# Neighbourhood attention: score tiles of one head and four strips, from 32x32 matmuls

## The chip, the cores and the metric

The kernel runs on all eight cores of a Trainium2 chip. Each core has a matrix engine (TensorE, PE, with its weight loads shown as PEld), a vector engine (VectorE, DVE), a scalar engine (ScalarE, ACT), a general one (GpSimd, POOL) and SyncE (SP), which issues DMAs here. The metric is the time of the slowest core in microseconds. SBUF and PSUM have 128 partitions; PSUM has eight banks of 512 floats per partition.

## The reference

Two images of 128 channels, 64x64 positions. Layer 0 normalises and applies neighbourhood attention with a 7x7 window, four heads of 32 channels and a relative position bias, then a projection and small dense products with norms and residuals; layer 1 is linear attention and a mixture of eight experts. What matters here:

```python
qkv = (x @ qkv_w.T + qkv_b).reshape(Bb, Hh, Ww, 3, HEADS, DH).transpose(3, 0, 4, 1, 2, 5)
q = qkv[0] * DH ** (-0.5)
attn = jnp.einsum('bnhwd,bnhwijd->bnhwij', q, Kw)      # Kw: the 7x7 keys around each position
attn = attn + rpb[:, bih, biw][None]
attn = jax.nn.softmax(attn.reshape(Bb, HEADS, Hh, Ww, k * k), -1)
out = jnp.einsum('bnhwij,bnhwijd->bnhwd', attn, Vw)
return out @ proj_w.T + proj_b
```

## The kernel before

Every core computes layer 0 of its whole image and then its share of layer 1. The attention stage is the second block of the program. The image is cut into 8 bands (NBLK) of 8 rows, a band into 8 strips (STRIPS) of 8 columns, and a strip of a band into two tiles t of 4x8 = 32 positions (NQ). The 32 queries of a tile look at a frame of 10x14 = 140 keys (NK) that holds all their windows; what lies outside a position's window gets a bias so large that its exponential is zero.

The unit of work is a pair g = 8m + s (band m, strip s), 64 in all. For each pair:

- scores(g), PE, L1026: two matmuls (t = 0, 1) into bank SP[g % 3]. The stationary operand is Q with 128 columns, four heads by 32 queries, laid out block-diagonally (Q is cleared once, and each head's values fill only that head's 32 partitions), the moving operand is KEY with all 128 channels. A tile of scores therefore holds four heads of one strip in its 128 partitions.
- score(g), DVE, L912: adds the bias table tab and takes the minimum (two instructions, each with the read of the accumulator smin); exps(g), ACT, L977; recip(g), DVE, L920; normalise into the zeroed frame FR, POOL, L869.
- turn(g), PE, L1037: four transposes of FR into bank PP[g % 2]; store_pt(g): copies PP to PT, on ACT for three pairs of four, on DVE for one (L900).
- weigh(g), PE, L1052: 8 matmuls (two chunks c of keys by four heads h), values V stationary with 32 columns, PT moving with 64 columns, into the band's bank OP[m % 2]; each head has its own column group of PE (`tile_position=(0, h * DH)`).
- store_attn(m), ACT, L984, after a band.

The order on each engine is written out by hand. In step g, PE issues scores(g+5), turn(g) and weigh(g-2); DVE issues recip(g+2), score(g+4) and, if it is DVE's, store_pt(g-1); ACT exps(g+3) and store_pt(g-1). scores(g) waits until DVE has read pair g-3, turn(g) until the copy of pair g-2 out of the same bank PP is done. Between them, at fixed strips s, stand the steps of the rest of the layer: on PE project (s = 3) and project_w1 (s = 5) of the band before and queries of the band after next (s = 7), which share one bank QP; on DVE the statistics (sample, L149, and gather, L157) at s = 3, 4 and 5, and first_residual (L212) at s = 6. queries(m+2) waits for first_residual of band m-1, which reads QP. Q of the next band is stored by DVE in four instructions, one per head (store_q, L336), spread over three steps.

Before the stage SP builds the bias table with DMAs (L466 to L485): rpb goes into a table of column biases in DRAM, from there into tdram, and from there in three loads into tab; DVE negates tab at the end (L735), since the scores are kept negated. SP then issues the stores of V to DRAM (L372), and in the stage the loads of V by strip (L310).

Of the kernel before, what the change touches and what calls it, by code (L numbers as in the profile page):

```python
# [7 lines left out]
F32 = mybir.dt.float32  # L8
I32 = mybir.dt.int32
BF16 = mybir.dt.bfloat16  # L10
ALU = mybir.AluOpType
# [30 lines left out]
FAR = -1.0e30  # L42
DEEP = 5
SCORE_BANKS = 3

LEAD = dict(scores=5, score=4, exps=3, recip=2)
# [22 lines left out]
def build(nc, x, xt, kept, prep, rows, rpb, laT, expw, rw, rb, expb, own, out):  # L69
    ctx = ExitStack()  # L70
    with ctx:
# [120 lines left out]
        def project(pe, bank, m):  # L192

            pe.wait_ge(attn_stored, m + 1)
            wait(pe, q_ready, HEADS * min(m + 3, NBLK))
# [93 lines left out]
        Q = sb(attn_mem, "Q", [P, 2, 2 * STRIPS, HEADS, NQ])  # L289
        tab = sb(attn_mem, "tab", [P, 3, 3, NK])  # L290
# [89 lines left out]
        with ExitStack() as mem:  # L380
# [5 lines left out]
            far = sb(mem, "far", [P, 3 * NK])  # L386
            bvc = sb(mem, "bvc", [P, 1])
# [35 lines left out]
            tdram = nc.dram_tensor("bias_table", [3, 3, HEADS, QR, QC, NK], F32, kind="Internal").ap()  # L423
# [4 lines left out]
            pool_set, table_steps, table_neg = sem("pool_set"), sem("table_steps"), sem("table_neg")  # L428
            FAR_OUT, COLUMNS_OUT, TABLE_OUT = 16, 16 * (4 + 3 * QC), 16 * (4 + 3 * QC + 3 * QR)
            TABLE_IN = TABLE_OUT + 16 * 3  # L430
# [14 lines left out]
            def _(sp):  # L445
# [15 lines left out]
                sp.wait_ge(table_steps, FAR_OUT)  # L461
                for cc, c0 in enumerate((0, QC, W - QC)):
                    for qc in range(QC):
# [3 lines left out]
                                     rpb[:, :, idx:idx + K]).then_inc(table_steps, 16)  # L467
                    part = slice(cc * 3 * NK, (cc + 1) * 3 * NK)
                    sp.dma_start(tdram.rearrange("r c h a b k -> (r c h a b k)").rearrange("(p n) -> p n", p=P)[:, part],
# [5 lines left out]
                for rc, r0 in enumerate((0, QR, H - QR)):  # L475
                    for qr in range(QR):
                        start = min(max(r0 + qr - R, 0), H - K)
                        at, idx = start - (r0 - R), start - (r0 + qr) + K - 1
                        sp.dma_start(tdram[rc, :, :, qr, :, at * KC:(at + K) * KC].rearrange("c h q n -> (c h) q n"),
# [4 lines left out]
                for cc in range(3):  # L484
                    sp.dma_start(tab[:, cc, :, :], tdram[:, cc].rearrange("r h a b k -> (h a b) r k")).then_inc(table_steps, 16)  # L485
# [5 lines left out]
            def _(pool):  # L491
# [13 lines left out]
                nc.gpsimd.memset(Q[:], 0.0).then_inc(pool_set, 1)  # L505
# [34 lines left out]
            def _(act):  # L540
                act.dma_start(prep_in[:], prep).then_inc(prep_ready, 16)
                act.dma_start(row[:], rows).then_inc(small_in, 16)
# [34 lines left out]
                act.wait_ge(prep_ready, 16)  # L577
                nc.scalar.activation(W2[:], w123_in[:, 1, :], ACT.Copy, scale=vec[:, VI["g3"]:VI["g3"] + 1]).then_inc(w_scaled, 1)
                act.wait_ge(pool_set, 13)
# [17 lines left out]
            def _(dve):  # L597
                dve.wait_ge(kept_in, 16)
                dve.wait_ge(prep_ready, 16)
# [9 lines left out]
                gain(WV[:], wqkv_in[:, 2, :], "g1")  # L609

# [119 lines left out]
                dve.wait_ge(pool_set, 13)  # L730
                for h in range(HEADS):
                    store_q(dve, PREP[0], 0, h)

                dve.wait_ge(table_steps, TABLE_IN)
                nc.vector.tensor_scalar(tab[:], tab[:], -1.0, None, ALU.mult).then_inc(table_neg, 1)  # L735

            @block.tensor
            def _(pe):
                mm = nc.tensor.matmul
                pe.wait_ge(kept_in, 16)  # L740
                pe.wait_ge(prep_ready, 16)
# [52 lines left out]
        with ExitStack() as mem:  # L794
# [9 lines left out]
            PT = sb(mem, "PT", [CHK, DEEP, 2, 2, P])  # L804
            SP = [ps(mem, f"SP{i}") for i in range(SCORE_BANKS)]
            PP = [ps(mem, f"PP{i}") for i in range(2)]
            OP = [ps(mem, f"OP{i}") for i in range(2)]
            QP = ps(mem, "QP")
            PROJECTED, PROJECTED_W1 = SP[(PAIRS - 3) % SCORE_BANKS], SP[(PAIRS - 2) % SCORE_BANKS]
# [43 lines left out]
            def tiles(m, s):  # L853

                rc = [0 if i == 0 else 2 if i == H // QR - 1 else 1 for i in (2 * m, 2 * m + 1)]
# [953 lines left out]
```

## Time and profile before

| | before |
|---|---|
| median of 3 runs | 293.65 us (293.18 to 293.91) |
| the profiled execution: span | 291.9 us (slowest core; cores 289.6 to 291.9) |
| PE busy | 249.2 us (85%), 2409 records |
| DVE busy | 213.6 us (73%) |
| ACT busy | 175.3 us (60%) |
| POOL busy | 154.3 us (53%) |
| score matmuls L1026 | 256 records, 46.0 us |
| turns L1037 | 256 records, 38.8 us |
| weighing L1052 | 1024 records, 27.4 us |
| Q stores L336 | 28 records, 20.9 us on DVE |

The profiled execution's own time is its span of 291.9 us; the median of the timed runs is 1.7 us above it. The attention stage runs from about 57 to 186 us. An fp32 matmul leaves two records in the trace, and records of PE overlap, so one's length is not its cost in the stream: the cost is the distance from a block's start to the next block's start. PEld is the loading of the stationary operand. The granted clock is a share of full speed, where 1.00 is 2.4 GHz and 0.50 is 1.2 GHz. A row of time gives the start in us, the length in us, engine, line, operation, tiles and the number of merged instructions, and in brackets how long the engine had been idle before and for whom.

### The profile page before, as it was taken

Reading aid. Unit: us, or ns where it says so; the run is one execution under the profiler, and the core shown is the slowest. Engines: PE = TensorE matmul, PEld = TensorE weight load, DVE = VectorE, ACT = ScalarE, POOL = GpSimd, SP = SyncE. Lnnn points to the kernel's source line nnn. Section 1 sums busy time; section 2 is a strip of 40 time slices with the busy share of each in tenths; the row PEclk is TensorE's granted clock in tenths of the full one; section 3 lists DMA queues with packets and bytes.
Section 4 is the critical chain, followed back from the end, with each engine's and each line's share of the span. In section 5 each row is a group of like instructions: output and inputs, shape, how many; then the busy total and the mean of one; then the engine's idle time right before and its main releaser. Section 6 shows DMA issues by size and latency. Waiting matters only on the chain. (4 is left out here: it accounts for less than half of the span.)

```text
span 291.9 us, 7651 instructions; the slowest of 8 cores (289.6 to 291.9 us)
## 1 busy us (share of the span) xinstructions
PE 249.2 (85%) x2409; PEld 192.2 (66%) x2409; DVE 213.6 (73%) x1035; ACT 175.3 (60%) x519; POOL 154.3 (53%) x196
## 2 busy tenths in 40 slices
PE   0357699896999999999999999895999976998984
PEld 0342477576878787878787878583978774764431
DVE  0569978765395969788887877678587774395895
ACT  0201598685685766758585986484688663615454
POOL 9027966785446575665656595257445550011363
PEclk9999599997999999999999999997799999799998
DMA  6944324923323225100000000000000000000002
GB/s 147 287 119 131 104 42 119 279 80 89 102 82 86 82 83 136 28 2 4 0 4 2 3 3 2 0 2 1 3 0 1 2 0 0 2 1 0 2 1 72
DMA packets 21099, 15.37 MB, mean 53 GB/s; under 512 B 4115, under 2 KB 19652, under 8 KB 21060
## 3 DMA queue, kind: packets, MB, share of 16 engines
q1 hardware_dynamic: 20912, 14.43, 18.8%
q10 hardware_dynamic: 148, 0.46, 0.4%
q8 instruction: 20, 0.33, 0.4%
q14 instruction: 19, 0.16, 0.2%
HBM read 11.06 MB, written 4.31 MB: 53 GB/s over the span
## 5 line engine op out<-in xcount | busy, mean ns | idle before, releaser
L977 ACT ACTIVATE E<-S,smin 128x140 f32<-128x140 f32 x128 | 51.3, 403 | 26.3 <-DVE smin L912 25.8
L168 POOL TENSOR_TENSOR rs<-ve,halfneg 128x4 f32<-128x4 f32 x32 | 33.0, 1031 | 50.4 <-DVE ve L160 50.1
L869 POOL TENSOR_TENSOR FR<-E,erec 128x280 f32<-128x280 f32 x64 | 41.1, 654 | 24.7 <-DVE erec L920 23.1
L1026 PE MATMUL SP<-KEY,Q 128*128 128x140 f32 x256 | 46.0, 303 | 5.5 <-DVE Q L336 4.2
L1026 PEld LDWEIGHTS SP<-KEY,Q 128*128 128x128 f32 x256 | 35.0, 190 | 11.8 <-DVE Q L336 5.3
L1037 PE MATMUL PP<-keep,FR 128*112 128x128 f32 x256 | 38.8, 274 | 0.1
L912 DVE CUSTOM_DVE_ANT_0 S<-SP,tab 128x140 f32<-128x140 f32 x128 | 32.9, 294 | 8.2 <-PE SP L1026 7.7
L900 ACT ACTIVATE PT<-PP 112x512 f32<-112x512 f32 x48 | 28.0, 584 | 6.9 <-PE PP L1037 6.6
L1037 PEld LDWEIGHTS PP<-keep,FR 128*112 128x112 f32 x256 | 30.4, 134 | 0.4 <-issue 0.3
L336 DVE TENSOR_SCALAR Q<-QP,bq 32x512 f32<-32x512 f32 x28 | 20.9, 747 | 10.6 <-PE QP L327 9.9
L1052 PE MATMUL OP<-PT,V 112*32 112x64 f32 x1024 | 27.4, 225 | 0.2 <-DVE PT L900 0.2
L1052 PEld LDWEIGHTS OP<-PT,V 112*32 112x32 f32 x1024 | 17.2, 109 | 12.5 <-issue 11.8
L977 ACT ACTIVATION_READ_ACCUMULATOR E<-S,smin 128x1 f32 x128 | 24.2, 189 | 0.0
L236 ACT ACTIVATE att<-rT,nb,rs 128x128 f32<-128x128 f32 x32 | 13.7, 483 | 0.0
L1410 POOL TENSOR_TENSOR rs<-ve,halfneg 128x4 f32<-128x4 f32 x2 | 2.0, 1010 | 21.1 <-DVE ve L1530 21.1
L920 DVE RECIPROCAL erec<-esum 128x2 f32<-128x2 f32 x64 | 10.1, 158 | 4.2 <-ACT E L977 3.6
L1416 POOL TENSOR_TENSOR half<-prod 128x256 f32<-128x256 f32 x8 | 5.8, 727 | 13.8 <-ACT prod L1454 13.8
L533 POOL TENSOR_TENSOR trs<-tve,halfneg 128x4 f32<-128x4 f32 x8 | 9.2, 1148 | 7.2 <-DVE tve L697 7.1
L361 PEld LDWEIGHTS VP<-WV,Y 128*112 128x112 f32 x72 | 9.7, 191 | 4.1 <-issue 3.4
L567 ACT ACTIVATE yn<-rT,tnb,trs 128x128 f32<-128x128 f32 x16 | 7.0, 483 | 8.8 <-DVE tnb L704 8.8
L523 POOL TENSOR_TENSOR rT<-xT,wide_rows 128x512 f32<-128x512 f32 x8 | 11.2, 1411 | 1.3 <-ACT wide_rows L583 1.3
L157 DVE BATCH_NORM_AGGREGATE mvs<-bn 128x2 f32<-128x6 f32 x128 | 11.7, 154 | 0.0
(305 smaller groups left out, 607.9 us busy)
## 6 DMA issues: line engine op xcount, KB each, us to landing
V<-values SPq DMA_DIRECT2D x72, 56.0 KB
att<-in_x SPq DMA_DIRECT2D x4, 512.0 KB, 11.1
xT<-in_xt SPq DMA_DIRECT2D x4, 512.0 KB, 8.6
values<-vtok SPq DMA_DIRECT2D x9, 224.0 KB, 3.4
bias_table<-far SPq DMA_DIRECT2D x3, 210.0 KB
tab<-bias_table SPq DMA_DIRECT2D x3, 210.0 KB
EW<-in_expw SPq DMA_DIRECT2D x1, 512.0 KB
out<-oT SPq DMA_DIRECT2D x4, 128.0 KB, 1.8
```

The costliest lines, as they stand in the source:

```text
L157: inc(nc.vector.bn_aggr(mvs[k][:, d, t, :], bn[k][:, d, t, :]), f"mv{k}")
L168: inc(nc.gpsimd.tensor_tensor(rs[k][:, m, :], ve[k][:, m % 2, :], halfneg[:], ALU.pow), f"rs{k}")
L236: inc(nc.scalar.activation(xn[:, m % 2, tile(t)], rT[:, m, tile(t)], ACT.Identity, bias=nb[3][:, m, t:t + 1], scale=rs[3][:, m, t:t + 1]), ...
L336: nc.vector.tensor_scalar(Q[hs, m % 2, :, h, :], bank[hs, :].rearrange("p (t q) -> p t q", q=NQ), bq[hs, :], None, ALU.add).then_inc(q_rea ...
L523: nc.gpsimd.tensor_tensor(tiled(rT[:, m, :]), tiled(xT[:, m, :]), wide_row("scale"), ALU.mult).then_inc(xs_ready, 1)
L869: nc.gpsimd.tensor_tensor(frames[:, g % DEEP], E[:, g % DEEP], erec[:, g % DEEP, :].unsqueeze(2).broadcast_to([P, 2, NK]), ALU.mult).then_ ...
L900: ins = nc.scalar.activation(dst, src, ACT.Copy) if on_act(g) else nc.vector.tensor_copy(dst, src)
L912: nc.vector.tensor_tensor_reduce(S[:, g % DEEP, t, :], SP[g % SCORE_BANKS][:, t * NK:(t + 1) * NK], tab[:, cc, rc[t], :], 1.0, 3.0e38, ALU ...
L977: nc.scalar.activation(E[:, g % DEEP, t, :], S[:, g % DEEP, t, :], ACT.Exp, bias=smin[:, g % DEEP, t:t + 1], scale=-1.0, accum_out=esum[:, ...
L1026: ins = mm(SP[g % SCORE_BANKS][:, t * NK:(t + 1) * NK], Q[:, m % 2, t * STRIPS + s].rearrange("p h q -> p (h q)"), KEY[:, r0:r0 + KR, s * ...
L1037: ins = nc.tensor.transpose(PP[g % 2][0:CHK, at:at + P], FR[:, g % DEEP, (2 * t + c) * CHK:(2 * t + c + 1) * CHK], ident)
L1052: ins = mm(OP[m % 2][hs, 2 * NQ * s:2 * NQ * (s + 1)], V[:, m + c, s, hs], PT[:, g % DEEP, c, :, hs], start=c == 0, stop=c == 1, tile_posi ...
```

## The change

Score tiles hold four strips of one head instead of four heads of one strip. Four pairs g = 4n to 4n+3 now are the four heads of one half band (strips 0 to 3 or 4 to 7). Their scores come from 32 matmuls of 32x32 (two t, four strips j, four heads h), with each head's 32 channels as rows of PE and each strip's 32 queries as columns (`tile_position=(h * DH, j * NQ)`), head h into its own bank SP[h], all issued in one batch. Q is no longer block-diagonal: it is stored by one instruction for all heads and needs no clearing. Weighing is issued once per half band, for four strips and four heads (32 matmuls), and waits for the copies of all four pairs; PT has eight buffers; one bank OP serves all bands, since the freed bank is the fourth SP. The copies of PT alternate between ACT (even g) and DVE (odd g). The table tab is arranged by half band and head and loaded in eight pieces; rpb is negated in SBUF at the start of the program, instead of tab before the stage.

```diff
-        def store_q(dve, bank, m, h):
-
-            hs = slice(h * DH, (h + 1) * DH)
+        def store_q(dve, bank, m):
+
             dve.wait_ge(q_made, m + 1)
-            nc.vector.tensor_scalar(Q[hs, m % 2, :, h, :], bank[hs, :].rearrange("p (t q) -> p t q", q=NQ),
-                                    bq[hs, :], None, ALU.add).then_inc(q_ready, 1)
+            nc.vector.tensor_scalar(Q[:, m % 2], bank[:].rearrange("p (t q) -> p t q", q=NQ),
+                                    bq[:], None, ALU.add).then_inc(q_ready, 1)
...
+                sp.wait_ge(rpb_negated, 1)
...
-                for cc in range(3):
-                    sp.dma_start(tab[:, cc, :, :], tdram[:, cc].rearrange("r h a b k -> (h a b) r k")).then_inc(table_steps, 16)
+                for s in range(STRIPS):
+                    cc = 0 if s == 0 else 2 if s == STRIPS - 1 else 1
+                    sp.dma_start(tab[s % HALF * NQ:(s % HALF + 1) * NQ, s // HALF].rearrange("p h r k -> p (h r) k"),
+                                 tdram[cc].rearrange("h r a b k -> (a b) (h r) k")).then_inc(table_steps, 16)
...
-                nc.gpsimd.memset(Q[:], 0.0).then_inc(pool_set, 1)
...
-                nc.vector.tensor_scalar(tab[:], tab[:], -1.0, None, ALU.mult).then_inc(table_neg, 1)
...
             def on_act(g):
 
-                return g % 4 != 3
+                return g % 2 == 0
 
             def store_pt(eng, g):
                 if 0 <= g < PAIRS:
                     wait(eng, p_turned, g + 1)
-                    wait(eng, pv_done, g - DEEP + 1)
+                    wait(eng, pv_done, (g - PTS) // HEADS + 1)
...
                 for g in range(PAIRS):
                     m, s = pair(g)
                     recip(g + LEAD["recip"])
                     score(g + LEAD["score"])
+                    if s == 0 and 1 <= m < NBLK - 1:
+                        wait(dve, s_made, STRIPS * m)
+                        store_q(dve, QP, m + 1)
                     if not on_act(g - LAG["pt"]):
                         store_pt(dve, g - LAG["pt"])
...
                 def scores(g):
+
                     if g < PAIRS:
-                        m, s = pair(g)
-                        wait(pe, q_ready, HEADS * (m + 1))
+                        m = g // STRIPS
+                        wait(pe, q_ready, m + 1)
                         if m >= NBLK - 2:
                             pe.wait_ge(k_stored, NBLK)
-                        wait(pe, scored, 2 * (g - SCORE_BANKS + 1))
+                        wait(pe, scored, 2 * g)
                         for t in range(2):
                             r0 = BROWS * m + QR * t
-                            ins = mm(SP[g % SCORE_BANKS][:, t * NK:(t + 1) * NK],
-                                     Q[:, m % 2, t * STRIPS + s].rearrange("p h q -> p (h q)"),
-                                     KEY[:, r0:r0 + KR, s * QC:s * QC + KC], start=True, stop=True)
-                        ins.then_inc(s_made, 1)
+                            for j, s in enumerate(strips_of(g)):
+                                for h in range(HEADS):
+                                    hs = slice(h * DH, (h + 1) * DH)
+                                    ins = mm(SP[h][j * NQ:(j + 1) * NQ, t * NK:(t + 1) * NK], Q[hs, m % 2, t * STRIPS + s, :],
+                                             KEY[hs, r0:r0 + KR, s * QC:s * QC + KC], start=True, stop=True,
+                                             tile_position=(h * DH, j * NQ))
+                                    if t == 1 and j == HALF - 1:
+                                        ins.then_inc(s_made, 1)
...
-                def weigh(g):
-                    if g >= 0:
-                        m, s = pair(g)
-                        wait(pe, pt_ready[g % 2], g // 2 + 1)
+                def weigh(n):
+
+                    m = n // 2
+                    for i in range(2):
+                        pe.wait_ge(pt_ready[i], 2 * (n + 1))
+                    if n % 2 == 0:
+                        wait(pe, attn_stored, m)
+                    for j, s in enumerate(strips_of(HEADS * n)):
                         pe.wait_ge(v_in[s], 16 * (m + 2))
...
-                for g in range(LEAD["scores"]):
-                    if g == SCORE_BANKS:
-
-                        queries(pe, QP, 1)
-                        keys(pe, OP[1], NBLK - 1)
-                    scores(g)
+                scores(0)
+                queries(pe, QP, 1)
+                pe.wait_ge(q_ready, 2)
+                keys(pe, QP, NBLK - 1)
                 for g in range(PAIRS):
                     m, s = pair(g)
-                    scores(g + LEAD["scores"])
+                    if g % HEADS == 0:
+                        scores(g + LEAD["scores"])
                     turn(g)
...
-                    weigh(g - LAG["weigh"])
+                    if g % HEADS == LAG["weigh"] - 1 and g >= HEADS:
+                        weigh(g // HEADS - 1)
```

How the instructions stand on the engines. PE's program before, in the second half of a band: scores of a later pair, turn of this one, weighing of an earlier one, and between them the product with W1 (WPZ) and the queries (WQ):

```order
L1026 MATMUL SP<-KEY,Q 128x140 x2
L1037 MATMUL PP<-keep,FR 112x128 x4
L1052 MATMUL OP<-PT,V 32x64 x8
L1026 MATMUL SP<-KEY,Q 128x140 x2
L1037 MATMUL PP<-keep,FR 112x128 x4
L1052 MATMUL OP<-PT,V 32x64 x8
L177 MATMUL QP<-bias,ones 128x512
L183 MATMUL QP<-WPZ,att 128x128 x4
L1026 MATMUL SP<-KEY,Q 128x140 x2
L1037 MATMUL PP<-keep,FR 112x128 x4
L1052 MATMUL OP<-PT,V 32x64 x8
L1026 MATMUL SP<-KEY,Q 128x140 x2
L1037 MATMUL PP<-keep,FR 112x128 x4
L327 MATMUL QP<-Y,WQ 128x256 x2
L1052 MATMUL OP<-PT,V 32x64 x8
```

PE's program after, the same half band: one batch of scores, two turns, one weighing, the product with W1, two turns, the queries:

```order
L1032 MATMUL SP<-KEY,Q 32x140 x32
L1044 MATMUL PP<-keep,FR 112x128 x8
L1060 MATMUL OP<-PT,V 32x64 x32
L178 MATMUL QP<-bias,ones 128x512
L184 MATMUL QP<-WPZ,att 128x128 x4
L1044 MATMUL PP<-keep,FR 112x128 x8
L328 MATMUL QP<-Y,WQ 128x256 x2
L1032 MATMUL SP<-KEY,Q 32x140 x32
```

The 4 x 2 score matmuls of a half band have moved together ahead of its first turn, and the 4 x 8 of the weighing behind its second.

DVE's program before, around strips 7 and 0 (the rows of the accumulator are those with smin alone): a residual, scores, and the four stores of Q spread over the steps:

```order
L212 SCALAR_TENSOR_TENSOR rT<-QP,rs,rT 128x128 x4
L920 RECIPROCAL erec<-esum 128x2
L912 ISA S,smin<-SP,tab 128x140
L912 ISA smin 128x1
L912 ISA S,smin<-SP,tab 128x140
L912 ISA smin 128x1
L336 TENSOR_SCALAR Q<-QP,bq 32x16x32
L920 RECIPROCAL erec<-esum 128x2
L912 ISA S,smin<-SP,tab 128x140
L912 ISA smin 128x1
L912 ISA S,smin<-SP,tab 128x140
L912 ISA smin 128x1
```

DVE's program after, at the first strip of a band: the score that needs the new batch, then the one store of Q, then the copy of PT:

```order
L926 RECIPROCAL erec<-esum 128x2
L917 ISA S,smin<-SP,tab 128x140
L917 ISA smin 128x1
L917 ISA S,smin<-SP,tab 128x140
L917 ISA smin 128x1
L336 TENSOR_SCALAR Q<-QP,bq 128x512
L906 COPY PT<-PP 112x512
L926 RECIPROCAL erec<-esum 128x2
```

The one store of Q now stands behind the first score of a band and ahead of the copy of PT that the next turn but one needs; before, the copy stood ahead of the second of the four.

## Rows read from the trace of the kernel before

**Rows 1.** Busy time of each engine (its instructions), granted clock, 80 to 180 us
```profile
80.00:180.00 100.00, 98.06 (x1428) 80.78 (x1427) 81.08 (x451) 72.90 (x265) 62.27 (x80) 1.00 0.15 38
```

**Rows 2.** Who PE waited for, 55 to 185 us: total, times, longest
```profile
PE SP L1026 <- DVE Q L336: 4.2, 7, 2.2
```

**Rows 3.** PE in order of time: start, length, line, tiles, records
```profile
119.82 0.39 PE L177 MATMUL QP<-bias,ones 96*128 96x512 bf16 x1
...
120.94 0.65 PE L1026 MATMUL SP<-KEY,Q 128*128 128x140 f32 x4
121.43 0.60 PE L1037 MATMUL PP<-keep,FR 128*112 128x128 f32 x4
121.96 0.43 PE L1052 MATMUL OP<-PT,V 112*32 112x64 f32 x16
122.32 0.76 PE L1026 MATMUL SP<-KEY,Q 128*128 128x140 f32 x4
122.91 0.60 PE L1037 MATMUL PP<-keep,FR 128*112 128x128 f32 x4
123.35 1.16 PE L327 MATMUL QP<-Y,WQ 128*128 128x256 f32 x4
...
124.80 0.75 PE L1026 MATMUL SP<-KEY,Q 128*128 128x140 f32 x4
...
132.22 0.65 PE L1026 MATMUL SP<-KEY,Q 128*128 128x140 f32 x4
...
140.05 0.75 PE L1026 MATMUL SP<-KEY,Q 128*128 128x140 f32 x4
```

**Rows 4.** PE's records on tile OP in flight, in slices of 0.02 us
```profile
121.96:121.98 0.02, 0.02 (x4) 0.02 (x4) 0.00 (x0) 1.00 0.00 0
...
122.04:122.06 0.02, 0.02 (x8) 0.02 (x12) 0.00 (x0) 1.00 0.00 0
...
122.16:122.18 0.02, 0.02 (x16) 0.02 (x6) 0.00 (x0) 1.00 0.00 0
```

**Rows 5.** DVE in order of time
```profile
55.05 1.25 DVE L735 TENSOR_SCALAR tab<-tab 128x1260 f32<-128x1260 f32 x1
...
67.14 0.76 DVE L336 TENSOR_SCALAR Q<-QP,bq 32x512 f32<-32x512 f32 x1
...
121.20 1.13 DVE L212 SCALAR_TENSOR_TENSOR rT<-QP,rs,rT 128x128 f32<-128x128 f32 x4 [0.87 <-PE QP L183]
...
132.04 0.68 DVE L900 COPY PT<-PP 112x512 f32<-112x512 f32 x1
132.65 0.88 DVE L149 BATCH_NORM_STATS2 bn<-QP 128x6 f32<-128x128 f32 x4
133.44 0.15 DVE L920 RECIPROCAL erec<-esum 128x2 f32<-128x2 f32 x1
133.51 0.28 DVE L912 CUSTOM_DVE_ANT_0 S<-SP,tab 128x140 f32<-128x140 f32 x1
...
133.94 0.37 DVE L157 BATCH_NORM_AGGREGATE mvs<-bn 128x2 f32<-128x6 f32 x4
...
134.92 0.17 DVE L920 RECIPROCAL erec<-esum 128x2 f32<-128x2 f32 x1
```

**Rows 6.** PE in order of time, band 0
```profile
67.96 1.30 PE L1026 MATMUL SP<-KEY,Q 128*128 128x140 f32 x4 [2.22 <-DVE Q L336]
```

**Rows 7.** POOL in order of time, before the stage
```profile
18.91 0.56 POOL L515 TENSOR_TENSOR gn_scale<-gvar,halfneg 128x1 f32<-128x1 f32 x1 [11.18 <-DVE gvar L642]
```

**Rows 8.** SP's DMA issues in order of time, before and into the stage
```profile
47.98 1.46 SPq L485 DMA_DIRECT2D tab<-bias_table  x3
49.48 6.52 SPq L372 DMA_DIRECT2D values<-vtok  x8
56.65 14.84 SPq L310 DMA_DIRECT2D V<-values  x20
```

**Rows 9.** Busy time and granted clock, 68 to 71 us
```profile
68.00:71.00 3.00, 3.00 (x14) 2.98 (x15) 1.40 (x7) 0.42 (x3) 0.86 (x3) 0.50 0.28 78
```

More of the change, by code:

```diff
@@ L41 @@
 OWN = NBLK // SHARES
-FAR = -1.0e30
+FAR = 1.0e30
 DEEP = 5
-SCORE_BANKS = 3
-LEAD = dict(scores=5, score=4, exps=3, recip=2)
+HALF = STRIPS // 2
+PTS = 2 * HEADS
+LEAD = dict(scores=HEADS, score=4, exps=3, recip=2)
 LAG = dict(pt=1, weigh=2)
@@ L194, in project @@
             pe.wait_ge(attn_stored, m + 1)
-            wait(pe, q_ready, HEADS * min(m + 3, NBLK))
+            wait(pe, q_ready, min(m + 3, NBLK))
             done(pe, "x1_ready", m - 1)
@@ L728, in _ @@
                         rest(REST_AT[k])
-                dve.wait_ge(pool_set, 13)
-                for h in range(HEADS):
-                    store_q(dve, PREP[0], 0, h)
+                dve.wait_ge(pool_set, SET_ALL)
+                store_q(dve, PREP[0], 0)
                 dve.wait_ge(table_steps, TABLE_IN)
-                nc.vector.tensor_scalar(tab[:], tab[:], -1.0, None, ALU.mult).then_inc(table_neg, 1)
             @block.tensor
@@ L803, in build @@
             frames = FR[:, :, KC:].rearrange("p s (t n) -> p s t n", n=skip)[:, :, :, 0:NK]
-            PT = sb(mem, "PT", [CHK, DEEP, 2, 2, P])
-            SP = [ps(mem, f"SP{i}") for i in range(SCORE_BANKS)]
+            PT = sb(mem, "PT", [CHK, PTS, 2, 2, P])
+            SP = [ps(mem, f"SP{h}") for h in range(HEADS)]
             PP = [ps(mem, f"PP{i}") for i in range(2)]
-            OP = [ps(mem, f"OP{i}") for i in range(2)]
+            OP = ps(mem, "OP")
             QP = ps(mem, "QP")
-            PROJECTED, PROJECTED_W1 = SP[(PAIRS - 3) % SCORE_BANKS], SP[(PAIRS - 2) % SCORE_BANKS]
+            PROJECTED, PROJECTED_W1 = SP[0], SP[1]
             BEFORE = [(3, 5, 6, 7)] * (NBLK - 1) + [(0, 1, 2, 4)]
@@ L851, in pair, with strips_of, row_class @@
                 return divmod(g, STRIPS)
-            def tiles(m, s):
-                rc = [0 if i == 0 else 2 if i == H // QR - 1 else 1 for i in (2 * m, 2 * m + 1)]
-                return rc, 0 if s == 0 else 2 if s == STRIPS - 1 else 1
+            def strips_of(g):
+                return range(HALF * (g // HEADS % 2), HALF * (g // HEADS % 2 + 1))
+            def row_class(m, t):
+                return 0 if 2 * m + t == 0 else 2 if 2 * m + t == H // QR - 1 else 1
             @block.gpsimd
@@ L906, in score @@
                     if g < PAIRS:
-                        m, s = pair(g)
-                        rc, cc = tiles(m, s)
+                        m, h = g // STRIPS, g % HEADS
                         wait(dve, s_made, g + 1)
@@ L953, in _ @@
                         offset(dve, 3, m - 2)
-                    if m == 0:
-                        for h in range(s, min(s + 1, HEADS)):
-                            store_q(dve, QP, 1, h)
-                    if s == 7 and m + 2 < NBLK:
-                        wait(dve, s_made, STRIPS * (m + 1))
-                        store_q(dve, QP, m + 2, 0)
-                    for h in ((1,), (2, 3))[s] if s < 2 else ():
-                        if m >= 1 and m + 1 < NBLK:
-                            store_q(dve, QP, m + 1, h)
                 for g in range(PAIRS, PAIRS + LAG["pt"]):
@@ L1039, in turn @@
                     ins.then_inc(p_turned, 1)
-                def weigh(g):
-                    if g >= 0:
-                        m, s = pair(g)
-                        wait(pe, pt_ready[g % 2], g // 2 + 1)
+                def weigh(n):
[5 more added lines that the diff above has]
+                    for j, s in enumerate(strips_of(HEADS * n)):
                         pe.wait_ge(v_in[s], 16 * (m + 2))
-                        if s == 0:
-                            wait(pe, attn_stored, m - 1)
                         for c in range(2):
@@ L1094, in _ @@
                         if s == 4:
-                            pe.wait_ge(scored, 2 * (PAIRS - 2))
+                            pe.wait_ge(scored, 2 * (PAIRS - HEADS + 1))
                             project(pe, PROJECTED, m - 1)
                         if s == 6:
-                            pe.wait_ge(scored, 2 * (PAIRS - 1))
+                            pe.wait_ge(scored, 2 * (PAIRS - HEADS + 2))
                             project_w1(pe, PROJECTED_W1, m - 1)
-                for g in range(PAIRS, PAIRS + LAG["weigh"]):
-                    weigh(g - LAG["weigh"])
+                weigh(PAIRS // HEADS - 1)
                 warm(PP[0])
```

58 lines of the change are left out of this document (35 added, 23 removed).

## The prediction

> **What bounds the kernel now.** First the busy time of the attention stage: from 80 to 180 us PE is busy 98.06 of 100 us, DVE 81.08, ACT 72.90, POOL 62.27, and the granted clock is 1.00 [rows 1]. Then who PE waits for in that stage: only 4.2 us, for the stores of Q [rows 2]. So PE's own stream is the bound, and the table of the engine's work in order of time says what the stream holds. One band (eight steps of PE) lasts from 124.80 to 140.05, 15.25 us. A step has a score block of two 128x128 matmuls (122.32 to 122.91; with the block that follows a projection 120.94 to 121.43), a turn of 0.53 (121.43 to 121.96) and a weighing of 0.36 (121.96 to 122.32). The first half of the band lasts 7.42 us (124.80 to 132.22) and holds one projection, the second 7.83 us (to 140.05) and holds the product with W1 (1.12, 119.82 to 120.94) and the queries (1.09, 123.35 to 124.80 less a weighing of 0.36) [rows 3]. Scores are 8 x 0.59 = 4.7 us of a band. A saving there counts fully, as long as PE isn't made to wait.
>
> **What the change does to PE's work.** Per half band there is one batch of 32 matmuls of 32x32 instead of four score blocks (4 x 0.59 = 2.36 us), and one weighing of 32 matmuls instead of four of 8 (4 x 0.36 = 1.44 us).
>
> The weighing is seen in the trace. Its 16 records run in four groups of four, one for each column group of the array: 4 are in flight at 121.96, 8 at 122.04 and 16 at 122.16 [rows 4], so a group of four, with 64 columns, takes about 0.067 us, and 0.09 is left of the 0.36 for the change of shape and the first group. Four weighings in a row are 16 x 0.067 + 0.08 = 1.15 us: 0.29 us saved per half band.
>
> The score batch, call it T, is not seen. It has 64 records of 140 columns. A group of four records (four heads) takes 0.067 x 140/64 = 0.147 us if it streams side by side as the weighing does; the score blocks of now also take 0.59/4 = 0.147 per record. The ends: (a) 16 groups one behind the other, 16 x 0.147 = 2.35, or 2.1 us if the plain streaming rate of the first groups holds (4 records in 0.02 us, then 0.13 per group); (b) everything overlaps that has its own 32x32 tile: a tile has 4 records of its own, 4 x 0.147 = 0.6, with the change of shape 0.7 us; (c) the four heads don't stream together at all, 64 x 0.12 = 7.7 us. The nearest row is the weighing, where matmuls that lie in different column groups stream together though each has its own moving data. In the batch the next strip is such another column group. I therefore take it that the second record of one strip overlaps the first of the next: 8 steps of 0.147 and 0.1 for the change of shape, T = 1.3 us. PE's own work in a band falls by 2 x (2.36 - 1.3) + 2 x 0.29 = 2.7 us.
>
> **What it does to the waits.** Before, scores run five pairs ahead in three banks and PE takes a block as soon as one bank is free. Now the four banks are filled at once: PE's batch for pairs g+4 to g+7 waits until DVE has read pair g+3, and DVE has nothing to score until the batch is out. Behind the batch PE can do only turn g. Turn g+1 needs the bank PP of pair g-1 free, its copy is odd and so always DVE's now, and DVE's copy stands behind the score of g+4 (in strip 0 also behind the store of Q), which needs the batch. Before, that copy was often ACT's and no score ahead of it waited. The durations are DVE's: a product of PE reaches DVE 0.26 us after PE's stream has gone on (120.94 to 121.20), a result of DVE reaches PE after 0.06 (67.14 + 0.76 to 67.96); two score instructions are 0.43, reciprocal and score 0.50, a copy 0.61 to the next start or 0.68 to its own end, statistics of four tiles 0.79, the aggregation of two norms 0.98, the residual 1.13, a store of Q 0.75 [rows 3, 5, 6].
>
> First half, in us from the end of the batch in PE's stream. DVE: 0.26 + 0.43 + 0.75 (Q) + 0.68 (copy), and 0.06 to PE: turn g+1 starts at 2.18, while turn g was over at 0.53, so PE stands for 1.65. Then 0.53 (turn), 1.15 (weighing), 1.06 (two turns), 1.12 (projection): 6.04, and the next batch T: 7.34. Before 7.42.
>
> Second half. Turn g+1 starts at 0.26 + 0.43 + 0.68 + 0.06 = 1.43 (0.9 us stand), and the W1 product ends at 1.43 + 0.53 + 1.15 + 1.12 = 4.23. DVE meanwhile: 0.69 score, 0.61 copy, 0.79 statistics, 0.50, 0.98 aggregation, 0.50, 0.61 copy (4.68), 1.13 residual: 5.81. PE's two turns end at 5.29, but the queries wait for the residual, since both use QP: 5.87 + 1.09 = 6.96, and T: 8.26. Before 7.83. Here DVE's chain is later than PE's. It had been hidden because DVE could run ahead.
>
> A band is 7.34 + 8.26 = 15.6 us instead of 15.25: 0.35 more. The gain of 2.7 us in PE's work is eaten by 1.65 + 0.9 us of standing behind the batches and 0.6 before the queries. Six bands (1 to 6) are alike: 6 x 0.35 = +2.1, taken as +2.0 us.
>
> **The other edits.** DVE's load falls: one store of Q per band instead of four, each 0.76 whether 32 or 128 partitions wide (taken from the 32-wide one; all lanes work side by side), against two more copies of 0.68 per band: already in the chains above. ACT loses the same copies and isn't waited for. Clearing Q on POOL goes, which only lengthens a wait of 11.18 us before 18.91; the negation of the bias table (1.25 us at 55.05) goes too, but SP ends later: it issues table loads at 0.49 each from 47.98 (3, now 8), and behind them the eight value stores until 56.0, and the stage begins at once after that (56.65) [rows 5, 7, 8]. Five more loads are +2.4 us at the start of the stage. In band 0 some of it comes back: PE stood 2.22 us at 67.96 for the fourth head's Q, and its clock was 0.50 from 68 to 71 [rows 6, 9]; with one store that is gone, but band 0 now has the batch waits. I take +1.0 for start and band 0 together (bounds -1 and +3). Band 7 has one batch and its waits instead of three late score blocks, and at the very end the last weighing of 1.15 us stands behind the last copy where one of 0.36 did: together +1.0 (0 to +2).
>
> Sum: 2.0 + 1.0 + 1.0 = +4.0 us. The profiled execution spans 291.9 us, and the median of the runs is 293.65, 1.7 us above; the change is added to the median: 297.7 us. Each 0.1 us of T is 14 x 0.1 = 1.4 us of the whole.
>
> **Rivals.**
> - *The groups of four don't overlap (T = 2.1)*: 14 x 0.8 = +11.2 on the forecast, 308.9 us. For it: in the weighing every later group follows only after the former has streamed, and nothing before shows two strips at once on the same rows. Against it: there the groups share their tiles, here neighbouring ones don't.
> - *The batch is short and the kernel gets faster (T = 0.7)*: 14 x 0.6 = 8.4 us less than forecast, 289.3 us. It decides below T of about 1.0, where the forecast's +4.0 is used up. The place is the score batch of each half band: all sixteen tiles stream at once and the price is only that of one tile's four records. For it: four records start within 0.02 us [rows 4]. Against it: each strip's first record has to queue behind the second one of the strip before, if PE starts in order. The Trainium skill says of this case ("TensorE: Matmul & The Clock Gate", part 3 on packing small matmuls) that 16 tiles of 32x32 gave 10.6 times the speed of one after the other. By that rule 64 x 0.12 / 10.6 = 0.72 us, an estimate from the page's factor; no run here shows it yet. The same side would be reached by DVE's chain being 0.3 us shorter in each half than I added up.
> - *The clock falls*: PE now stands up to 1.65 us 14 times; the only fall in this stage came after 2.22 us of standing, and then PE ran 3 us at 0.50 [rows 6, 9]. If it fell in every first half, about 1.5 us each time, 7 x 1.5 = +10 us: 308. Against it: 1.65 is shorter, and PE stays busy about 80%.
> - *The heads don't stream together (T = 7.7)*: 14 x 6.4 = +90 us. Nothing in the trace excludes it, as no matmul now uses 32 rows.
>
> **How the numbers follow.** The forecast's case, T between 1.0 and 1.7, has 0.42; non-overlapping groups 0.24; the short batch 0.25; the clock 0.06; serial heads 0.03. A difference under 0.3% (0.9 us) can't be told from none. Faster: 0.25 and 0.02 of the forecast's case, 0.27; same 0.07, which is the rest of that case's lower edge; slower 0.66. The range goes from the short batch, 289.0, to the non-overlapping groups with a little more start, 310.0; the likeliest case alone is 294 to 302.
>
> **What would show it.** The score lines of PE: from a batch's first matmul to the next turn, 1.3 us (0.7 or 2.1 for the rivals). PE's waits: about 1.65 us before turn 1 of each band with DVE's copy of PT as releaser, 0.9 us before turn 5, and queries behind the residual. PE's busy time from 80 to 180 falls from 98 to some 80. DVE's waits for SP, once per half band. The weighing 1.15 us per 32 matmuls. The start of the stage at 59 instead of 56.6. If PE's waits are there but a band is under 15 us, T or DVE's chain was sized too large; if PE stays over 95% busy, the tiles don't stream together.

## The result, and the profile after

The changed kernel takes 298.02 us (median of 4 runs, 296.3 to 298.5) beside 293.78 us for the kernel before. The ratio is 1.0128, 95% interval 1.009 to 1.0166: it is slower by 1.3%. A second measurement, below, gave 1.0096 (1.0064 to 1.0127). The forecast was 297.7 us.

| | before | after |
|---|---|---|
| span of the profiled execution | 291.9 us | 294.5 us |
| PE busy | 249.2 us (85%) | 227.2 us (77%) |
| DVE busy | 213.6 us | 200.2 us |
| start of the stage on PE (slowest core's trace) | 56.62 | 60.20 |
| one band (2 to 5 of the bands 0 to 7) | 15.26 us | 15.72 us |
| bands 1 to 6 together | 91.06 us | 92.82 us |

PE does 22 us less and the kernel isn't faster. The page after, its busy line and the lines that answer to the score matmuls, the turns and the weighing; behind the bar stands the engine's idle time before them and who ended it:

```profile
PE 227.2 (77%) x3177; PEld 168.7 (57%) x3177; DVE 200.2 (68%) x1027; ACT 168.0 (57%) x503; POOL 149.8 (51%) x195
...
L1044 PE MATMUL PP<-keep,FR 128*112 128x128 f32 x256 | 39.7, 283 | 22.7 <-DVE PT L906 13.7
...
L1032 PE MATMUL SP<-KEY,Q 32*32 32x140 f32 x1024 | 18.8, 308 | 4.4 <-PEq L380 4.4
...
L1060 PE MATMUL OP<-PT,V 112*32 112x64 f32 x1024 | 17.6, 220 | 1.3 <-issue 1.3
```

The score matmuls fell from 46.0 us to 18.8 and the weighing from 27.4 to 17.6. What came instead is the 22.7 us of idle time ahead of the turns. Busy time by engine from 80 to 180 us, the row that answers to [rows 1]:

```profile
80.00:180.00 100.00, 78.03 (x1951) 60.39 (x1952) 71.79 (x438) 65.49 (x249) 59.56 (x76) 1.00 0.16 41
```

PE went from 98.06 of 100 us to 78.03, DVE from 81.08 to 71.79: no engine is the bound any more. Who PE waited for in the stage (total, times, longest), as [rows 2]:

```profile
PE PP L1044 <- DVE PT L906: 13.7, 14, 1.4
PE PP L1044 <- POOL FR L875: 9.0, 13, 0.9
```

And one band of PE in order of time, as [rows 3]; the bracket is the idle time before the row:

```profile
125.05 1.12 PE L1032 MATMUL SP<-KEY,Q 32*32 32x140 f32 x64
126.09 0.65 PE L1044 MATMUL PP<-keep,FR 128*112 128x128 f32 x4
128.09 0.62 PE L1044 MATMUL PP<-keep,FR 128*112 128x128 f32 x4 [1.35 <-DVE PT L906]
128.65 1.10 PE L1060 MATMUL OP<-PT,V 112*32 112x64 f32 x64
129.68 1.08 PE L1044 MATMUL PP<-keep,FR 128*112 128x128 f32 x8
130.60 0.38 PE L178 MATMUL QP<-bias,ones 96*128 96x512 bf16 x1
130.82 1.05 PE L184 MATMUL QP<-keep,att 128*128 128x128 f32 x8
131.80 1.12 PE L1032 MATMUL SP<-KEY,Q 32*32 32x140 f32 x64
...
134.19 0.62 PE L1044 MATMUL PP<-keep,FR 128*112 128x128 f32 x4 [0.69 <-DVE PT L906]
134.74 1.10 PE L1060 MATMUL OP<-PT,V 112*32 112x64 f32 x64
...
137.61 0.65 PE L1044 MATMUL PP<-keep,FR 128*112 128x128 f32 x4 [0.55 <-POOL FR L875]
139.20 0.65 PE L1044 MATMUL PP<-keep,FR 128*112 128x128 f32 x4 [0.94 <-POOL FR L875]
139.68 1.16 PE L328 MATMUL QP<-Y,WQ 128*128 128x256 f32 x4
140.77 1.12 PE L1032 MATMUL SP<-KEY,Q 32*32 32x140 f32 x64
```

A batch of scores costs 1.04 us of the stream (125.05 to 126.09) where four blocks cost 2.36, a weighing 1.03 where four cost 1.44. In each half band stands a wait for DVE's copy (1.35 and 0.69), and in the second half two for POOL (0.55 and 0.94). The four sum to 3.53 us of idle time, and each stop costs 0.12 to 0.16 more, since the record before it runs out first (turn g is over in the stream at 126.62, the next starts at 128.09: 1.47, not 1.35): 4.05 us in all. Against that stands what a band saves. Before, its eight score blocks cost 4.51 us and not 8 x 0.59 = 4.72, since the two that follow a projection or the product with W1 cost 0.49 each (120.94 to 121.43 in [rows 3]); the two batches cost 1.04 and 1.05, so scores fell by 2.42. The weighing fell from 8 x 0.36 = 2.88 to 2.07, by 0.81, and the old stop for Q, 0.39 us of the stream, is gone. Stops of 4.05 less these 3.62 make 0.43 of the 0.46 us by which a band is longer.

Bands 1 and 6 are not like the four between them: band 1 takes 14.75 us (78.84 to 93.59) where it took 15.26, band 6 takes 15.17 where it took 14.75. All six together, from step 8 to step 56, are 1.8 us longer (79.01 to 170.07 before, 78.84 to 171.66 after).

Why the copy is late is seen on DVE in the same stretch, which answers to [rows 5]:

```profile
126.15 0.30 DVE L917 CUSTOM_DVE_ANT_0 S<-SP,tab 128x140 f32<-128x140 f32 x1 [2.64 <-PE SP L1032]
...
126.60 0.75 DVE L336 TENSOR_SCALAR Q<-QP,bq 128x512 f32<-128x512 f32 x1
127.27 0.68 DVE L906 COPY PT<-PP 112x512 f32<-112x512 f32 x1
```

DVE idles 2.64 us for the batch with a copy behind it that it could have made, as the run with the copy ahead shows below. Then it scores, stores Q, and only then makes the copy, which ends at 127.95; the turn comes at 128.09. POOL in the second half:

```profile
135.92 1.01 POOL L169 TENSOR_TENSOR rs<-ve,halfneg 128x4 f32<-128x4 f32 x1 [4.70 <-DVE ve L161]
136.90 0.65 POOL L875 TENSOR_TENSOR FR<-E,erec 128x280 f32<-128x280 f32 x1
137.51 1.01 POOL L169 TENSOR_TENSOR rs<-ve,halfneg 128x4 f32<-128x4 f32 x1
138.49 1.88 POOL L875 TENSOR_TENSOR FR<-E,erec 128x280 f32<-128x280 f32 x3
```

It waits 4.70 us with a square root (L169) at the head of its queue for DVE's variances, and the normalisations of strips 6 and 7, whose inputs are ready, stand behind that one and the next. The order is the same as before the change. There it did no harm:

```profile
134.60 1.01 POOL L168 TENSOR_TENSOR rs<-ve,halfneg 128x4 f32<-128x4 f32 x1 [3.45 <-DVE ve L160]
135.59 0.65 POOL L869 TENSOR_TENSOR FR<-E,erec 128x280 f32<-128x280 f32 x1
```

The square root began 9.80 us after the start of its band (124.80), now 10.87 (125.05), and PE came to the turn of strip 6 at 136.69, 0.45 us after the normalisation was done.

### The profile page after: what moved, and what is told of

Its sections match the earlier page's. It is cut to its first block and busy times, and to the rows that moved or that the text cites. A ratio compares the mean times of both kernels' runs of the same rounds, so it can differ in the third digit from the quotient of the medians.

```text
span 294.5 us, 9083 instructions; the slowest of 8 cores (292.7 to 294.5 us)
## 1 busy us (share of the span) xinstructions
PE 227.2 (77%) x3177; PEld 168.7 (57%) x3177; DVE 200.2 (68%) x1027; ACT 168.0 (57%) x503; POOL 149.8 (51%) x195
## 5 line engine op out<-in xcount | busy, mean ns | idle before, releaser
L169 POOL TENSOR_TENSOR rs<-ve,halfneg 128x4 f32<-128x4 f32 x32 | 32.9, 1029 | 59.5 <-DVE ve L161 59.2
L1044 PE MATMUL PP<-keep,FR 128*112 128x128 f32 x256 | 39.7, 283 | 22.7 <-DVE PT L906 13.7
L1044 PEld LDWEIGHTS PP<-keep,FR 128*112 128x112 f32 x256 | 27.1, 135 | 33.7 <-issue 20.1
L1032 PE MATMUL SP<-KEY,Q 32*32 32x140 f32 x1024 | 18.8, 308 | 4.4 <-PEq L380 4.4
L906 ACT ACTIVATE PT<-PP 112x512 f32<-112x512 f32 x32 | 18.6, 583 | 6.1 <-PE PP L1044 5.9
L906 DVE COPY PT<-PP 112x512 f32<-112x512 f32 x32 | 21.9, 685 | 0.0
L1032 PEld LDWEIGHTS SP<-KEY,Q 32*32 32x32 f32 x1024 | 12.1, 107 | 11.8 <-issue 9.3
L1060 PE MATMUL OP<-PT,V 112*32 112x64 f32 x1024 | 17.6, 220 | 1.3 <-issue 1.3
L1060 PEld LDWEIGHTS OP<-PT,V 112*32 112x32 f32 x1024 | 15.1, 110 | 4.1 <-issue 3.9
L279 DVE SCALAR_TENSOR_TENSOR xT<-Z,rs,xT 128x128 f32<-128x128 f32 x28 | 7.9, 344 | 6.0 <-PE Z L184 4.2
```

The source lines that it names most:

```text
L169: inc(nc.gpsimd.tensor_tensor(rs[k][:, m, :], ve[k][:, m % 2, :], halfneg[:], ALU.pow), f"rs{k}")
L906: ins = nc.scalar.activation(dst, src, ACT.Copy) if on_act(g) else nc.vector.tensor_copy(dst, src)
L1032: ins = mm(SP[h][j * NQ:(j + 1) * NQ, t * NK:(t + 1) * NK], Q[hs, m % 2, t * STRIPS + s, :], KEY[hs, r0:r0 + KR, s * QC:s * QC + KC], star ...
L1044: ins = nc.tensor.transpose(PP[g % 2][0:CHK, at:at + P], FR[:, g % DEEP, (2 * t + c) * CHK:(2 * t + c + 1) * CHK], ident)
L1060: ins = mm(OP[hs, 2 * NQ * s:2 * NQ * (s + 1)], V[:, m + c, s, hs], PT[:, (HEADS * n + h) % PTS, c, :, j * NQ:(j + 1) * NQ], start=c == 0, ...
```

## The experiments

The theory: PE's work did fall as the change promises, and what it saves goes into waits for instructions that stand in DVE's and POOL's queues behind one that itself waits for the batch. The main rival: the batch makes the loop between PE and DVE itself longer, so that taking one wait away only moves it. Ratios are to the kernel before on the same chip, with 95% intervals.

**The batched weighing alone, on the kernel before.**

```diff
-                    weigh(g - LAG["weigh"])
+                    if g % 4 == 1 and g >= 4:
+                        weigh(g // 4 - 1)
...
-                for g in range(PAIRS, PAIRS + LAG["weigh"]):
-                    weigh(g - LAG["weigh"])
+                weigh(PAIRS // 4 - 1)
```

(with eight buffers of PT, and pv_done counted per half band, as in the changed kernel)

> The kernel before with only the weighing batched (32 matmuls per half band, behind its second turn; PT with eight buffers; scores, banks and copies as before). PE is the bound there, so what batching saves counts fully: the batch was 1.03 us in the changed kernel against 4 x 0.36 = 1.44, 0.41 us for each of 15 half bands, 6 us, less 0.7 at the end where the last batch stands behind the last copy. Theory: 293.8 - 5.5 = 288.3 us. Rival (the saving doesn't count because the batch delays the release of the PT buffers and the storing of the attention): 293 to 294 us.

Measured: 0.9916 (0.9888 to 0.9943), 2.5 us faster. That lies between the theory (5.5 us) and its rival. Only the first full band is as short as the theory says, 14.35 us (80.54 to 94.89) instead of 15.26. The four bands behind it take 15.01 to 15.02 us each, the six together 88.88 (80.54 to 169.42) instead of 91.06, 2.2 less, which is about what the time shows.

```profile
80.54 0.65 PE L1027 MATMUL SP<-KEY,Q 128*128 128x140 f32 x4
94.89 0.65 PE L1027 MATMUL SP<-KEY,Q 128*128 128x140 f32 x4
...
169.42 0.65 PE L1027 MATMUL SP<-KEY,Q 128*128 128x140 f32 x4
```

The saving is taken back by new waits, even here: 4.2 us for DVE's copy, once in each band, and 2.2 us for POOL, once in each of five:

```profile
PE PP L1038 <- DVE PT L901: 4.2, 6, 0.7
...
PE PP L1038 <- POOL FR L870: 2.2, 5, 0.5
```

Outside these bands, 1.3 us is the wait before the last weighing, as in the changed kernel, and the stage began at 57.6 us in the mean of the cores (58.98 on the slowest) where it began at 56.6; the cause of the later start is not known.

**DVE's copy ahead of the score, on the changed kernel.**

```diff
                     recip(g + LEAD["recip"])
+                    if not on_act(g - LAG["pt"]):
+                        store_pt(dve, g - LAG["pt"])
                     score(g + LEAD["score"])
                     if s == 0 and 1 <= m < NBLK - 1:
                         wait(dve, s_made, STRIPS * m)
                         store_q(dve, QP, m + 1)
-                    if not on_act(g - LAG["pt"]):
-                        store_pt(dve, g - LAG["pt"])
```

> The changed kernel with DVE's copy of PT issued before the score of its step instead of behind it. Theory: turn g+1 stands 1.35 us in each first half and 0.70 us in each second half only because that copy stands behind the first score of the new batch (and in strip 0 behind the store of Q). With the copy ahead these 13.7 us of PE's waits go, DVE does the copy while it would idle for the batch, and a band is up to 2.05 us shorter; in the second half the chain of POOL (reciprocal square root ahead of two normalisations) takes over part of it, so 1.35 + 0.6 per band, 7 bands, about -13 us: 285 us (283 to 288). Rival (the batch itself or DVE's total work is the bound and the wait only moves): under 4 us gained, 294 us or more.

Measured: 0.9795 (0.976 to 0.983), 288.1 us, which is 3.0 to 3.3% or 9 to 10 us less than the changed kernel (1.0096 and 1.0128), and 6 us less than before. All waits for the copy are gone; POOL's are what remains:

```profile
PE PP L1044 <- POOL FR L875: 10.8, 13, 0.9
```

A band is 13.97 us (120.41 to 134.38) instead of 15.72, 1.75 less where 1.95 were expected; the 285 us expected for the whole (283 to 288) were missed by 3. The wait was a matter of order, and it did not move to another place in DVE's queue, as the main rival had it. With it gone the batch is a gain. The same order on the kernel before was not run; PE waited there for DVE's stores of Q and, once, 0.2 us for a copy, so the order had little to give back.

**Only the store of Q behind the copy, on the changed kernel.**

```diff
+                    if not on_act(g - LAG["pt"]):
+                        store_pt(dve, g - LAG["pt"])
                     if s == 0 and 1 <= m < NBLK - 1:
                         wait(dve, s_made, STRIPS * m)
                         store_q(dve, QP, m + 1)
-                    if not on_act(g - LAG["pt"]):
-                        store_pt(dve, g - LAG["pt"])
```

> The changed kernel with DVE's store of Q moved behind the copy of PT in strip 0 (the copy itself stays behind the score). Theory: the store of Q, 0.67 us, is a part of the 1.35 us for which PE stands before turn 1 of a band; with the store behind the copy that wait is 0.68 as in the second half. Six bands have such a store: -4 us against the changed kernel, about 293.8 us, ratio 1.000. Rival (the store of Q is then late and the normalisations or the next reciprocal take over): under 1 us gained.

Measured: 1.0026 (1.0006 to 1.0047) beside 1.0096 (1.0064 to 1.0127) of the changed kernel on the same chip: 0.7%, 2 us, where 4 were expected. The wait fell as expected, and part of it came back at once:

```profile
125.50 0.65 PE L1044 MATMUL PP<-keep,FR 128*112 128x128 f32 x4
126.84 0.62 PE L1044 MATMUL PP<-keep,FR 128*112 128x128 f32 x4 [0.70 <-DVE PT L906]
127.40 1.10 PE L1060 MATMUL OP<-PT,V 112*32 112x64 f32 x64
128.43 1.31 PE L1044 MATMUL PP<-keep,FR 128*112 128x128 f32 x8
```

1.35 became 0.70, but the two turns behind the weighing now last 1.14 us of the stream (128.43 to the projection at 129.57) instead of 0.92. A band is 15.30 us, 0.42 less rather than 0.67.

**The changed kernel again.**

> The changed kernel again, so that it stands beside the others on one chip: 1.013 of the kernel before, 1.009 to 1.017.

Measured: 1.0096 (1.0064 to 1.0127).

**POOL's normalisations ahead of its square roots, on the changed kernel.**

```diff
-                    if 1 <= m <= IN_NA and s == 5:
+                    if 1 <= m <= IN_NA and s == 6:
                         rstd(pool, 2, m - 1)
...
-                    if m >= 2 and s == BEFORE[m][2]:
+                    if m >= 2 and s == (7 if m < NBLK - 1 else BEFORE[m][2]):
                         rstd(pool, 3, m - 2)
```

> The changed kernel with POOL's reciprocal square root of norm 2 moved from behind the normalisation of strip 5 to behind that of strip 6, and that of norm 3 from behind strip 6 to behind strip 7. Theory: in the second half of a band PE waits 0.55 and 0.94 us for POOL, whose normalisations of strips 6 and 7 stand behind a square root that waits 4.7 us for DVE; with the order changed both waits go and the queries start when the residual is done, 1.05 us earlier per band, 6 bands: -6 us, 292 us. Rival (the residual and with it the queries end no earlier, since the square root is now later): within 1 us of the changed kernel, 297 to 298 us.

Measured: 0.999 (0.996 to 1.0019), 294.0 us: 3 to 4 us less than the changed kernel, of 6 expected. POOL's waits fell from 9.0 to 1.6 us; the queries now wait for the residual, as the prediction had said for the changed kernel itself:

```profile
PE PP L1044 <- DVE PT L906: 13.8, 14, 1.4
...
PE QP L328 <- DVE rT L213: 1.9, 5, 0.5
PE PP L1044 <- POOL FR L875: 1.6, 6, 0.8
```

**Both order edits.**

> The changed kernel with both edits: DVE's copy of PT ahead of the score of its step, and POOL's normalisations of strips 6 and 7 ahead of the reciprocal square roots. Theory: the waits are in series in a band, so the gains add up, about 13 + 6 us: 279 to 282 us. PE's own work in a band is about 12 us, DVE's about 11, so neither bounds before that. Rival (both waits end in one DVE chain, which then bounds): no better than the better of the two alone, 284 us or more.

Measured: 0.9628 (0.9581 to 0.9675), 284.0 us. Against the changed kernel's 1.0128 the edits gave 3.3% and 1.4% alone, and 5.0% together. They add up, so the rival (one DVE chain behind both) falls: together they are 4 us better than the better one alone. The 279 to 282 us expected were missed, since the copy alone had brought less than expected. The band is 13.0 us (90.91 to 103.91).

**The order within a batch.**

```diff
                         for t in range(2):
-                            for j, s in enumerate(strips_of(g)):
-                                for h in range(HEADS):
+                            for h in range(HEADS):
+                                for j, s in enumerate(strips_of(g)):
```

> The changed kernel with the loops of a score batch turned round: heads outside, strips inside, so that four matmuls in a row share their rows of the array and write one bank, where now four in a row have different rows and write four banks. Theory: all sixteen tiles stream side by side whatever the order (16 records started within 0.1 us in the changed kernel), so the batch stays at 1.04 us (0.95 to 1.15) and the time within 1.5 us of the changed kernel, 298 us. Rival (tiles that share rows or a bank stream one after the other): the batch takes 2 us or more and the kernel 14 x 1 = 14 us more, 312 us.

Measured: 1.0065 (1.0037 to 1.0093). The batch is unchanged:

```profile
132.18 1.12 PE L1032 MATMUL SP<-KEY,Q 32*32 32x140 f32 x64
133.23 0.65 PE L1044 MATMUL PP<-keep,FR 128*112 128x128 f32 x4
134.43 0.62 PE L1044 MATMUL PP<-keep,FR 128*112 128x128 f32 x4 [0.55 <-DVE PT L906]
```

1.05 us: matmuls with the same rows and the same bank stream beside each other as well as those with different ones, and the rival falls. The time is 0.3 to 0.6% below the changed kernel's, which fits 14 shorter waits: both waits behind a batch are 0.15 us shorter (0.55 instead of 0.69, and 1.20 instead of 1.35), since bank 0 is complete and DVE can begin before the last heads are out.

**Four of the table loads late.**

```diff
-                for s in range(STRIPS):
+                for s in range(HALF):
...
             def _(sp):
+                for s in range(HALF, STRIPS):
...
                 for n, (ch, s) in enumerate(value_loads):
...
+                        if g == HEADS:
+                            wait(dve, table_steps, TABLE_IN + 16 * HALF)
                         wait(dve, s_made, g + 1)
```

> The changed kernel with the four loads of the bias table for strips 4 to 7 moved from before the attention stage to its beginning, ahead of the loads of V; DVE waits for them before it scores pair 4. Theory: SP sets the start of the stage, and there its eight table loads (4.97 us instead of 1.46) and slower value stores (9.27 instead of 6.52) cost 3.5 us; with four of the loads gone from there the stage starts 2 to 4 us earlier, at about 57.5 instead of 60.2, and PE, which idles for a shorter time, keeps its clock: 295 us (-2 to -4). Rival (band 0 waits for V or for the late loads and gives it back): within 1 us of the changed kernel.

Measured: 1.0036 (1.0015 to 1.0057), 295.4 us: 2 to 3 us less than the changed kernel. The stage started between 56.1 and 57.6 us on the eight cores, instead of at 60.2 in the mean. In the trace band 0 gave part of it back, 2.3 us of DVE's waiting for the late loads:

```profile
DVE S L923 <- DMA tab<-bias_table: 2.3, 1, 2.3
```

**All three edits, and with the batch turned round.**

> All three edits on the changed kernel: copy of PT ahead of the score, POOL's normalisations ahead of its square roots, four table loads late. Theory: the three places are apart, so the gains add up: with both order edits it was 0.963 of the kernel before, and the earlier start takes another 2 to 3 us: 280 to 281 us, 0.955. Rival (the earlier start is lost in band 0): 283 to 284 us, 0.963.

Measured: 0.9518 (0.9482 to 0.9553), 280.7 us. As expected.

> The fastest kernel so far (copy ahead of the score, normalisations ahead of the square roots, four table loads late: 0.952) with the order of a batch turned, heads outside and strips inside. Turned alone it shortened each wait behind a batch by 0.15 us, since bank 0 is released before the last four matmuls. With the copy ahead of the score no such wait is left, so the theory says no difference beyond 1 us: 0.950 to 0.954. Rival (DVE's start on the batch is still on the path): 14 x 0.15 = 2 us less, 0.945.

Measured: 0.9386 (0.9352 to 0.942), 277.4 us. The theory of this run was wrong and its rival right, with some to spare: 1.3%, nearly 4 us. A band is 12.7 us (88.69 to 101.39, and to 114.10), and PE is busy 65.90 of 70 us:

```profile
80.00:150.00 70.00, 65.90 (x1707) 51.95 (x1705) 58.47 (x359) 50.85 (x205) 47.96 (x63) 1.00 0.21 56
...
PE QP L328 <- DVE rT L213: 1.7, 4, 0.5
...
PE PP L1050 <- POOL FR L879: 0.9, 4, 0.2
```

Against 13.0 us with the old order (103.91 to 116.91 on the kernel with both order edits), 0.3 us per band. The first half went from 5.60 us (90.91 to 96.51) to 5.44, the second from 7.40 to 7.26, where the wait for POOL fell from 0.38 to 0.23 and the queries start 0.14 us earlier in the half. An earlier start of DVE still shortens its chain, on which I had not counted once the copy stood ahead. That is 1.8 us in six bands; the rest of the 4 us wasn't traced to a place. This is the fastest version: 6% faster than the kernel before, with the score matmuls of the change.

## Why the prediction was right, and where its steps missed

The cause, a gain in PE's work that waits eat, was right. Not all steps were, and that the total (297.7 against 298.0) came so close is in part luck: in a band PE saves 3.2 us instead of 2.7 and stands 4.05 instead of 3.15, and the parts outside the bands missed in both directions. Up to the end of the last weighing the trace gives -0.2 for start and band 0, +1.8 for the six bands and +1.95 for band 7, 3.5 us of the 4.0 forecast; 0.9 comes back behind the stage (spans 291.9 and 294.5), which wasn't followed. The medians differ by 4.2 us, and by 2.8 in the second measurement.

- *The batch T.* Taken as 1.3 us between 0.7 and 2.1; measured 1.04. The step of the sum that failed is the eight steps of 0.147 us, in which four records start and the next four wait: the first 32 records start within 0.25 us (last section). The Trainium skill's factor of 10.6 for sixteen packed tiles ("TensorE: Matmul & The Clock Gate", part 3) had given 0.72 us as an estimate, and the trace lies between the two.
- *The weighing batch.* Estimated 1.15, measured 1.03 us.
- *The first wait.* Predicted 1.65 and 0.9 us from the end of turn g in the stream, measured so 1.47 and 0.81 (idle 1.35 and 0.69). The mechanism was right (its reversal gave back 9 to 10 us), each size a little too long.
- *The first half band* therefore took 6.75 us where 7.34 were forecast: 0.6 too pessimistic, and faster than the 7.42 of before [rows 3].
- *The second half* took 8.97 us where 8.26 were forecast. Here a wait was missed. I let the queries wait for the residual; it ended at 138.56, but turn 7 came only at 139.20, because POOL's normalisations stood behind two square roots, 1.01 us each, the first of them waiting for variances that DVE now computes 1.1 us later in the band. I had gone through the order of DVE and ACT step by step and not POOL's. The reordered POOL gave back 3 to 4 us.
- *The band.* 15.72 against 15.6 forecast: the two misses are of nearly equal size and opposite sign. That six bands are alike was wrong, as bands 1 and 6 show; the six together came to +1.8 where +2.0 was taken.
- *The start.* Predicted +2.4 us from five more issues at 0.49 [rows 8]. Measured +3.6 (56.62 to 60.20), from other parts:

```profile
33.36 9.23 SPq L483 DMA_DIRECT2D bias_table<-column_bias  x12
...
45.16 4.97 SPq L490 DMA_DIRECT2D tab<-bias_table  x8
50.18 9.27 SPq L372 DMA_DIRECT2D values<-vtok  x8
```

  The table loads took 3.5 us more and the value stores behind them 2.75 more (9.27 against 6.52), less 2.8 because they began earlier (45.16 against 47.98).
- *Band 0.* From the stage's start to step 8 PE took 18.64 us (60.20 to 78.84) where it took 22.39 before (56.62 to 79.01): 3.75 given back, of which I had counted 1.4 (2.4 at the start, 1.0 after band 0). Start and band 0 together were -0.2 us instead of +1.0.
- *Band 7 and the end.* From step 56 to the end of the last weighing 171.66 to 187.90, 16.24 us, against 170.07 to 184.36, 14.29: +1.95 where +1.0 was forecast.
- *The rivals.* That groups of four stream one after the other was refuted by the batch of 1.04 us and by the turned loops; that heads don't stream together by the same. The short batch was the nearest of them: 1.04 us is close to its bound of 1.0, yet the kernel is not faster. Without POOL's waits it would have been the same as before (0.999), and only with DVE's copy moved is it faster. In steady bands the clock was 1.00, so the clock rival fell there; at the start of the stage it did fall.

## What to carry to other kernels

When several small producer steps are joined into one batch, the consumer's queue gets a place where everything behind the first use waits for the whole batch. Look at what stands behind it on every engine, and put ahead of it whatever is ready and somebody waits for: here two edits of order turned 1.3% slower into 3.7% faster. When the engine that is the bound loses work, the chains of the others, hidden until then, decide; so walk through each engine's order, the idle ones too.

## What the runs showed of the hardware that was not expected

Sixteen 32x32 tiles do stream side by side, but not evenly. PE's records on the score banks in flight during one batch, in slices of 0.06 us (x is the number in flight, PE first, then weight loads):

```profile
131.84:131.90 0.06, 0.06 (x15) 0.06 (x26) 0.00 (x0) 1.00 0.00 0
...
132.02:132.08 0.06, 0.06 (x32) 0.04 (x3) 0.00 (x0) 1.00 0.00 0
...
132.20:132.26 0.06, 0.06 (x19) 0.04 (x1) 0.00 (x0) 1.00 0.00 0
...
132.56:132.62 0.06, 0.06 (x28) 0.06 (x7) 0.00 (x0) 1.00 0.00 0
```

32 records, by the program's order those of t = 0, start within 0.25 us; then hardly a weight load is seen for some 0.2 us, and the second 32 start over the 0.4 us behind it. Why the second set is slower was not tested.

In the faster versions PE sometimes stood in the middle of a block for no release that the profile shows. With both order edits, on the slowest core:

```profile
122.51 0.51 PE L1032 MATMUL SP<-KEY,Q 32*32 32x140 f32 x28
124.92 0.86 PE L1032 MATMUL SP<-KEY,Q 32*32 32x140 f32 x36 [1.90 <-issue]
```

```profile
125.00:129.00 4.00, 4.00 (x99) 3.35 (x102) 3.32 (x25) 2.20 (x9) 0.98 (x1) 0.59 0.03 8
```

The gap of 1.90 us stands in the same batch on five of eight cores (0.54 to 1.90 us), and on this one the mean granted clock of the next 4 us was 0.59, most of it at the lower level. The cause is open: the releaser is given only as "issue". The number of matmuls alone does not make such gaps, since the changed kernel executes the same 3177 records (before: 2409) and shows none inside a block of its stage.

SP's first eight issues of small column tables took 3.01 us from SBUF (changed kernel) and 5.16 from DRAM (before), with the same shapes. And after an idle time of 4.42 us before the stage PE ran its first two batches in 1.5 us instead of 1.04, and from 60 to 66 us at a granted clock of 0.50. With the late table loads it had stood 1.49 us, and the first batch took 1.03 us (57.61 to 58.64). What the lower clock cost was not taken apart from the later start.
